# The ends of layers 0, 1 and 2 done in chunks of seven tiles beside the pass that follows, and batch norm as a chunk pipeline

**Trace summary.** The page is one execution under the profiler, slowest core; times in us unless marked ns, Lnnn a source line. Parts: engine busy times, 40 slices in busy tenths (PEclk is TensorE's granted clock), DMA queues, the critical chain, the costliest instruction groups (busy, mean ns, idle before and its releaser), DMA issues. The chain is left out here.

```text
span 8663.5 us, 147672 instructions
## 1 busy us (share of the span) xinstructions
PE 5899.7 (68%) x31217; PEld 4279.6 (49%) x31217; DVE 4445.7 (51%) x11168; ACT 2112.0 (24%) x5293; POOL 5190.2 (60%) x5395
## 2 busy tenths in 40 slices
PE   6556657777448888657288887699955555555554
PEld 5444446666336666446166655344434444344443
DVE  7554444444346666469466666322245555455555
ACT  1112222222235555222155554111100000200000
POOL 2777757777457777327577776000047777277775
PEclk6677767676568888789688888899977777777777
DMA  2000010000133444210043434333333333333334
GB/s 72 2 2 14 14 18 8 8 8 8 27 97 105 107 106 107 49 34 4 14 106 104 105 104 93 121 145 157 145 115 103 104 103 103 72 104 103 104 103 106
DMA packets 605973, 651.18 MB, mean 75 GB/s; under 512 B 442484, under 2 KB 490176, under 8 KB 598848
## 3 DMA queue, kind: packets, MB, share of 16 engines
q0 software_dynamic: 223808, 444.16, 19.9%
q1 hardware_dynamic: 382080, 206.08, 8.1%
HBM read 465.81 MB, written 172.97 MB: 74 GB/s over the span
## 5 line engine op out<-in xcount | busy, mean ns | idle before, releaser
L1822 POOL DMA_INDIRECT sum_rows<-rows,sum_idx x3328 | 3169.6, 952 | 2210.6 <-DMA sum_idx<-c_by_dst_src_rel 971.8
L1887 PE MATMUL sum_ps<-sum_rows,sum_sel 128*128 128x256 f32 x3328 | 1216.6, 545 | 963.3 <-DMA sum_rows<-rows,sum_idx 963.3
L1887 PEld LDWEIGHTS sum_ps<-sum_rows,sum_sel 128*128 128x128 f32 x3328 | 931.8, 287 | 1248.5 <-issue 953.2
L2003 PE MATMUL sum_ps<-sum_rows,sum_sel 128*128 128x264 f32 (+1 forms) x3328 | 1245.0, 506 | 320.6 <-DVE layer_acc L2048 294.7
L1863 DVE TENSOR_TENSOR c_acc<-c_acc,sum_ps 128x256 f32 x1664 | 700.5, 421 | 1027.0 <-PE sum_ps L1887 888.9
L2003 PEld LDWEIGHTS sum_ps<-sum_rows,sum_sel 128*128 128x128 f32 x3328 | 685.6, 236 | 727.0 <-DVE layer_acc L2048 364.8
L388 POOL DMA_INDIRECT slots_by_src<-place_stage,place_idx x784 | 779.4, 994 | 376.3 <-issue 234.3
L388 POOL DMA_INDIRECT slots_by_dst<-place_stage,place_idx x832 | 820.4, 986 | 292.5 <-issue 252.3
L2040 DVE TENSOR_TENSOR sum_rows<-sum_rows 128x256 f32<-128x256 f32 x1664 | 700.9, 422 | 526.8 <-DMA sum_rows<-rows,sum_idx 526.8
L2296 PE MATMUL proj_ps<-proj_w,proj_h_t 128*128 128x512 f32 x1960 | 850.7, 593 | 0.1
L2048 DVE TENSOR_TENSOR layer_acc<-layer_acc,sum_ps 128x264 f32 (+1 forms) x1664 | 708.7, 426 | 253.1 <-issue 146.8
(11 more groups left out here) (357 smaller groups left out, 9055.3 us busy)
## 6 DMA issues: line engine op xcount, KB each, us to landing
rows<-proj_stage SPq DMA_DIRECT2D x49, 2560.0 KB
sum_rows<-rows,sum_idx POOLq DMA_INDIRECT x3328
place_own<-layer_att SPq DMA_DIRECT2D x832, 4.0 KB
slots_by_dst<-place_stage,place_idx POOLq DMA_INDIRECT x832
slots_by_src<-place_stage,place_idx POOLq DMA_INDIRECT x784
sum_own<-layer_pair SPq DMA_DIRECT2D x416, 8.0 KB
sum_own<-layer_pair SPq DMA_DIRECT2D x416, 4.0 KB
rows<-place_rows SPq DMA_DIRECT2D x49, 128.0 KB
```

Source lines behind the costliest of these rows:

```text
L1822: pool.indirect_dma_start(rows[:, j % 2, u, 0:D], None, table_dram, bass.IndirectOffsetOnAxis(ap=idx[:, j, u:u + 1], axis=0)).then_inc(s_g ...
L1887: pe.matmul(ps[:, u % BANKS, 0:D], sel[:, j % 2, u, :], rows[:, j % 2, u, :], start=True, stop=True).then_inc(s_agg, 1)
L2003: pe.matmul(ps[:, BANK0 + u % BANKS, 0:W], sel[:, j, u, :], rows[:, j % 2, u, 0:W], start=True, stop=True).then_inc(s_agg, 1)
```

**Starting point.**

| what | before |
| --- | --- |
| median of 3 runs | 8662.42 us (8661.81 to 8665.27) |
| the profiled execution's own time | 8665.4 us |
| its span in the profile | 8663.5 us |
| granted TensorE clock, mean | 0.771 |
| busy PE, DVE, ACT, POOL | 5899.7, 4445.7, 2112.0, 5190.2 us |
| the last sum of layer 0, 1, 2 starts (DVE, 0.42 or 0.43 us) | 3585.17, 5409.69, 7435.97 us |
| statistics of all 49 tiles (DVE) | 16.10 us |
| add or multiply of 128x1792 with 7 tiles, in `finish` (DVE) | 2018 ns |
| DVE copy of a tile in `project_rows` | 49 of 425 ns |
| `project_rows`: a run of its stores (SPq) | 37 tiles in 50.23 us |
| layer 2: weight load issued, first transposes start | 5462.40, 5479.84 us |
| layer 2: all relation products (PE, `relation_tables`) | 850.7 us busy, 0.1 us idle before them |
| layer 2: its DVE copies to the store's buffer | 169.5 us busy, 668.6 us idle before them |
| layer 2: its stores | 49 of 2560.0 KB |
| memset of `c.acc` behind it (DVE) | starts 6346.1 us, 10.5 us, idle 11.1 us before it |

**Computes.**

```python
h = jnp.maximum(_layernorm(x, axis=-1), 0.0)
x = x + _L0_gnn_ref(h, ...)   # attention, 8 heads; sum / denom; batch norm over the nodes; out + h
h = jnp.maximum(_layernorm(x, axis=-1), 0.0)
x = x + _L1_gnn_ref(h, ...)   # attention, 4 heads; sum / clip(sum of weights, 1e-16) + bias
h = jnp.maximum(_layernorm(x, axis=-1), 0.0)
x = x + _L2_gnn_ref(h, ...)   # h_all = einsum('ni,rio->nro', h, weight), 20 relations; relu(segment_sum)
h = jnp.maximum(_layernorm(x, axis=-1), 0.0)
x = x + _L3_gnn_ref(h, ...)   # affine norm, projection, degree norm; relu(segment_sum + bias)

def _layernorm(x, axis=-1, eps=1e-05):
    m = jnp.mean(x, axis=axis, keepdims=True)
    v = jnp.var(x, axis=axis, keepdims=True)
    return (x - m) / jnp.sqrt(v + eps)
# end of layer 0, on out = sums + bias:
    mean = jnp.mean(out, axis=0)
    var = jnp.var(out, axis=0)
    out = (out - mean) * jax.lax.rsqrt(var + BN_EPS) * gamma + beta
```

**Change tried.** The separate functions `softmax_mean`, `add_nodes`, `layer_norm_stats` and `start_acc` are gone. A class `Updating` does the end of a layer seven tiles at a time in seven slots (scale, add, statistics in four slots, scales of the norm). VectorE does chunk 0 and three slots of chunk 1 ahead of its tile loop and then one slot behind each tile; ScalarE takes each chunk's root. The loops of ScalarE and VectorE in the three passes are written out instead of looped. Batch norm works in seven chunks that TensorE, ScalarE and VectorE hand on to one another, and leaves its gain for the next pass; from chunk 3 on VectorE adds pairs of tiles so that TensorE has fewer. `relation_tables` stores 245 pieces of 512 KB from a ring of seven buffers instead of 49 of 2560 KB from two, loads its weights in the block that also divides and adds, and clears each chunk of `c.acc` after use. `c.acc` keeps one place, with D + 8 columns a tile, for all layers.

```diff
+class Updating:
+
+
+
+    CHUNK = 7
+    AHEAD = 3
...
+    def place(self, j):
+
+        at = j + self.AHEAD + self.CHUNK
+        return None if at >= NT else (at // self.CHUNK, at % self.CHUNK)
...
+    def dve_slot(self, dve, c, k, slot, first, second):
+
+        acc, x = c.acc[:, self.tiles(k), 0:D], c.x[:, self.tiles(k), :]
+        if slot == 0 and first is not None:
+            first(dve, acc, self.tiles(k)).then_inc(self.s_acc, 1)
+        elif slot == 1:
+            if first is not None:
+                dve.wait_ge(self.s_acc, k + 1)
+            second(dve, acc, x).then_inc(self.s_x, 1)
+        elif slot == 2:
+            wait(dve, self.s_scaled, 2 * k)
+            self.dve_rows(dve, c, k, (0, 1))
+        elif slot == 3:
+            self.dve_rows(dve, c, k, (2, 3))
+        elif slot == 4:
+            self.dve_rows(dve, c, k, (4, 5))
+        elif slot == 5:
+            self.dve_rows(dve, c, k, (6,))
+            self.dve_moments(dve, k)
+        elif slot == 6:
+            self.dve_scales(dve, c, k)
+
+    def dve_before(self, dve, c, first, second):
+        dve.memset(self.eps[:, :], EPS).then_inc(self.s_eps, 1)
+        for slot in range(self.CHUNK):
+            self.dve_slot(dve, c, 0, slot, first, second)
+        for slot in range(self.AHEAD):
+            self.dve_slot(dve, c, 1, slot, first, second)
+
+    def dve_beside(self, dve, c, j, first, second):
+        if self.place(j) is not None:
+            k, slot = self.place(j)
+            self.dve_slot(dve, c, k, slot, first, second)
...
+    def act_root(self, act, k):
+        act.wait_ge(self.s_var, k + 1)
+        act.activation(self.std[:, :], self.var[:, :], ACT.Sqrt, bias=self.eps[:, 0:1]).then_inc(self.s_std, 1)
+
+    def act_before(self, act):
+        act.wait_ge(self.s_eps, 1)
+        self.act_root(act, 0)
+
+    def act_beside(self, act, j):
+
+        if self.place(j) is not None and self.place(j)[1] == self.CHUNK - 1:
+            self.act_root(act, self.place(j)[0])
+
+    def act_ready(self, act, j):
+
+        if j % self.CHUNK == 0:
+            act.wait_ge(self.s_scaled, 2 * (j // self.CHUNK) + 2)
...
@@ project_rows @@
                 def body(j, k):
                     wait(act, s_tr, j - 1)
+                    up.act_ready(act, j)
                     hidden_rows(act, c, h, j, k).then_inc(s_h, 1)
                     if started(j, 2):
                         keep(j - 2, k)
-                node_tiles(act, body)
+                    up.act_beside(act, j)
+                up.act_before(act)
+                tiles_in_turn(body)
...
+                def first(dve, acc, tiles):
+                    return dve.tensor_tensor(acc, acc, c.gain[:, :].unsqueeze(1).to_broadcast([P, up.CHUNK, D]), ALU.mult)
+
+                def body(j, k):
+                    turned(j, k)
+                    up.dve_beside(dve, c, j, first, add_rows)
+                up.dve_before(dve, c, first, add_rows)
+                tiles_in_turn(body)
 
...
@@ project_normed @@
-                dve.memset(eps[:, :], EPS).then_inc(s_eps, 1)
+                up.dve_before(dve, c, None, add_positive)
...
+                def body(j, k):
+                    keep(j, k)
+                    up.dve_beside(dve, c, j, None, add_positive)
+                tiles_in_turn(body)
...
@@ softmax_mean and batch_norm_add become divide_and_normalise @@
+def divide_and_normalise(nc, c, name, heads, gamma_dram, bias_dram, gain):
...
+    CHUNK = 7
+    CHUNKS = NT // CHUNK
+    SINGLE = 3
+    HALF = CHUNK // 2
+    assert SINGLE >= 2
+        pairs = s.sb("pairs", [P, 2, HALF, D])
+        sq = s.sb("sq", [P, 2, CHUNK, D])
+        s_b, s_den, s_divided, s_paired, s_sum, s_mean = (
+            s.sem(x) for x in ("b", "den", "divided", "paired", "sum", "mean"))
+        s_dev, s_sq, s_sq_paired, s_sq_sum, s_var, s_std, s_gain = (
+            s.sem(x) for x in ("dev", "sq", "sq_paired", "sq_sum", "var", "std", "gain"))
+
+        def tiles(k):
+            return slice(k * CHUNK, (k + 1) * CHUNK)
+
+        def valid(k, i):
+            return LAST if k * CHUNK + i == NT - 1 else P
             @block.sync
             @block.tensor
+                for k in range(CHUNKS):
+                    pe.wait_ge(s_divided, k + 1)
+                    if k >= SINGLE:
+                        pe.wait_ge(s_paired, k - SINGLE + 1)
+                        for i in range(HALF):
+                            pe.matmul(ps[:, 0, 0:D], c.ones[:, :], pairs[:, k % 2, i, :], start=False, stop=False,
+                                      skip_group_check=True)
+                    for i in range(2 * HALF if k >= SINGLE else 0, CHUNK):
+                        m = valid(k, i)
+                        mm = pe.matmul(ps[:, 0, 0:D], c.ones[0:m, :], c.acc[0:m, k * CHUNK + i, 0:D],
+                                       start=k == 0 and i == 0, stop=False, skip_group_check=True)
+                    mm.then_inc(s_sum, 1)
+                for k in range(CHUNKS):
+                    pe.wait_ge(s_sq, k + 1)
+                    if k >= SINGLE:
+                        pe.wait_ge(s_sq_paired, k - SINGLE + 1)
+                    for i in range(HALF if k >= SINGLE else 0, CHUNK):
+                        if k >= SINGLE and HALF <= i < 2 * HALF:
+                            continue
+                        m = valid(k, i)
+                        mm = pe.matmul(ps[:, 1, 0:D], c.ones[0:m, :], sq[0:m, k % 2, i, :],
+                                       start=k == 0 and i == 0, stop=False, skip_group_check=True)
+                    if k >= SINGLE:
+                        for i in range(HALF):
+                            mm = pe.matmul(ps[:, 1, 0:D], c.ones[:, :], sq[:, k % 2, i, :], start=False, stop=False,
+                                           skip_group_check=True)
+                    mm.then_inc(s_sq_sum, 1)
             @block.scalar
+                for k in range(CHUNKS):
+                    act.wait_ge(s_dev, k + 1)
+                    wait(act, s_sq_sum, k - 1)
+                    act.activation(sq[:, k % 2, :, :], c.acc[:, tiles(k), 0:D], ACT.Square).then_inc(s_sq, 1)
+                act.activation(gain[:, :], gain[:, :], ACT.Sqrt, bias=eps[:, 0:1]).then_inc(s_std, 1)
             @block.vector
+                dve.memset(eps[:, :], EPS)
+                dve.tensor_scalar(den[:, :, :], c.acc[:, :, D:D + H], 1e-16, None, ALU.max).then_inc(s_den, 1)
+                dve.wait_ge(s_den, 1)
+                dve.reciprocal(den[:, :, :], den[:, :, :]).then_inc(s_den, 1)
+                dve.wait_ge(s_den, 2)
+                for k in range(CHUNKS):
+                    acc = c.acc[:, tiles(k), 0:D].rearrange("p t (h d) -> p t h d", h=H)
+                    dve.tensor_tensor(acc, acc, den[:, tiles(k), :].unsqueeze(3).to_broadcast([P, CHUNK, H, D // H]),
+                                      ALU.mult).then_inc(s_divided, 1)
+                    if k >= SINGLE:
+                        t = k * CHUNK
+                        dve.wait_ge(s_divided, k + 1)
+                        wait(dve, s_sum, k - 1 if k >= SINGLE + 2 else 0)
+                        dve.tensor_tensor(pairs[:, k % 2, :, :], c.acc[:, t:t + HALF, 0:D],
+                                          c.acc[:, t + HALF:t + 2 * HALF, 0:D], ALU.add).then_inc(s_paired, 1)
+                dve.wait_ge(s_sum, CHUNKS)
+                dve.scalar_tensor_tensor(out=mean[:, :], in0=ps[:, 0, 0:D], scalar=1.0 / N, in1=bias[:, :],
+                                         op0=ALU.mult, op1=ALU.add).then_inc(s_mean, 1)
+                dve.wait_ge(s_mean, 1)
+                dve.tensor_tensor(mean[:, :], bias[:, :], mean[:, :], ALU.subtract).then_inc(s_mean, 1)
+                dve.wait_ge(s_mean, 2)
+
+                def pair_squares(k):
+                    dve.wait_ge(s_sq, k + 1)
+                    dve.tensor_tensor(sq[:, k % 2, 0:HALF, :], sq[:, k % 2, 0:HALF, :],
+                                      sq[:, k % 2, HALF:2 * HALF, :], ALU.add).then_inc(s_sq_paired, 1)
+                for k in range(CHUNKS):
+                    acc = c.acc[:, tiles(k), 0:D]
+                    dve.tensor_tensor(acc, acc, mean[:, :].unsqueeze(1).to_broadcast([P, CHUNK, D]), ALU.add) \
+                        .then_inc(s_dev, 1)
+                    if k > SINGLE:
+                        pair_squares(k - 1)
+                pair_squares(CHUNKS - 1)
+                dve.wait_ge(s_sq_sum, CHUNKS)
+                dve.tensor_scalar(gain[:, :], ps[:, 1, 0:D], 1.0 / N, None, ALU.mult).then_inc(s_var, 1)
+                dve.reciprocal(gain[:, :], gain[:, :]).then_inc(s_gain, 1)
+                dve.wait_ge(s_gain, 1)
+                dve.tensor_tensor(gain[:, :], gain[:, :], gamma[:, :], ALU.mult).then_inc(s_gain, 1)
+                dve.wait_ge(s_gain, 2)
+                dve.wait_ge(s_dev, CHUNKS)
+                dve.wait_ge(s_divided, CHUNKS)
+
+
...
@@ relation_tables @@
+    PIECES = 7
...
-        stage = s.sb("stage", [P, 2, RELS * D])
```

(116 more changed lines are left out.)

100 lines of the change are left out of this document (47 added, 53 removed).

**Estimate beforehand.** Where the change acts, one engine was taken to work at a time. Net gains of 56 us (layer 0), 68 us (layer 1) and 17 us (layer 2) sum to 141 us: 8521 us, 8488 to 8560 us for 8 in 10.

**After the run.** New time over old: 0.9834, so faster.

| | before | after |
| --- | --- | --- |
| median | 8662.11 us (8660.49 to 8665.27, 4 runs) | 8519.22 us (8517.49 to 8519.78, 4 runs) |
| ratio to before | | 0.9834, 95% interval 0.9817 to 0.9851 |
| span of the profiled execution | 8663.5 us | 8518.0 us |

The page of the kernel after, its span and its engines' busy times. VectorE is as busy as before (4445.7 us), and so are the others: next to no work went away, it moved.

The account below looks back on a forecast made before the run.

Parts of the forecast that it names:

- Batch norm and the earlier start, layer 0: End of layer 0: mean some 18 us earlier, deviations and squares some 25 us, next pass's start a further 32 us.
- The payback in layer 0's pass: Pass after layer 0: updates beside its tiles lengthen it; taken as 19 us, leaving net 56 us for layer 0.
- the two terms: Pass after layer 0: about 8 us updates beside 2.9 us copies against some 9.5 us per seven tiles; 2 us instructions outreach two-tile ring.
- The payback in layer 3's pass: Pass after layer 2: some 12 us paid back from a start 29 us earlier, net 17 us.
- Layer 1: Early weight load brings first transpose 51 us earlier, updates cost nothing in the pass, memset and store wait save 17 us; net 68 us.
- The store risk: Relation pass: 245 stores of 512 KB fall behind TensorE, pass grows by 196 us, kernel ends at 8717 us; slower overall 0.03.

**Why the prediction held, and where two of its steps missed.**

**What made the kernel faster.** Whole-array instructions of one engine at the ends of three layers were taken out of the chain: batch norm's two sums overlap VectorE's passes (most of the 18.0 and 22.2 us gained there), most of gain, add and statistics lies beside the passes that follow, the relation weights load while the layer's end is computed, and the whole-array clearing and most of the wait for the last 2560 KB store are gone (18.6 us together, which no run takes apart). Three runs split this. With all updates done in front of the passes the kernel took 8595.6 us against 8519.2 us, so 76 of the 143 us come from work beside the passes, nearly all of it in layers 0 and 1. With batch norm's pairs of tiles left out, its two stretches took 7.0 us more. With its engines in addition made to wait for one another's whole array, they took a further 23.9 us. The remaining 9.3 us of the 40.2 us gained there are neither overlap nor pairs; most of them lie in the squares, which ScalarE now makes in seven pieces instead of 49.

**Batch norm and the earlier start, layer 0: right, the squares by 3 us too much.** The prediction had the mean 18 us earlier (measured 18.0), the squares 25 us (22.2) and the pass's start a further 32 us (34.3), together 75 us, measured 74.5 us. It reasoned with a seventh of a 13.22 us pass as about 2 us; the rows after have 2.02 us.

An instruction has a price of its own: a single row is 0.13 us longer than a seventh (1.89 us), and in the kernel without pairs seven chunks in a row took 13.64 us where one instruction took 13.22 us, 0.07 us for each of the six more. That agrees with the Trainium skill, "Perfetto Trace Analysis", section Optimizing Scalar/DVE Operations, which puts the overhead of a VectorE instruction on SBUF at about 60 ns and says that the profiled latency of one is about twice that.

**The payback in layer 0's pass: mis-sized.** The prediction took 19 us, for two things: VectorE's 8 us of updates and 2.9 us of copies in seven tiles exceed the 9.5 us that the tiles took, some 8 us over the pass, and 2 us instructions reach past two buffers, which leaves some 11 us for that. Measured: 4.7 us. With all updates in front of the pass it took 62.2 us, so the updates beside it cost 9.8 us, and the rest of the change gives 5.1 us back, which the prediction put at nothing. That is most likely the written-out loops: TensorE waited 7.1 us in 21 pieces for ScalarE's hidden rows before, and 0.3 us with them and no updates beside; but no run isolates them. The step that failed is the adding of the two terms. Seven tiles with a whole chunk beside them took 10.5 to 10.9 us, about the 10.9 us of work that the prediction counted, and 8.8 us with no update beside them. TensorE did wait for VectorE's transposed copy behind each of the ten 2 us instructions, 0.3 to 1.0 us at a time, but these 6.2 us are part of the 9.8 us and do not come on top of the load.

**The payback in layer 3's pass: mis-sized the other way, and for a reason that the prediction did not have.** It took some 12 us and gave no working for them. Measured: 29.2 us, and 31.1 us against the same pass without updates beside it (58.8 us). VectorE was busy for 50 of 91 us, so its load does not explain this. ScalarE waited 21.4 us in six pieces for a chunk's variance before its root, and VectorE takes that variance behind its copy of the tile that ScalarE has only just passed on: each of the six waits empties the pipe. TensorE stood idle for hidden rows for 17.2 us in the same six places, and it was busy 9.6 us longer than before the change (70.73 against 61.14 us), as the granted clock behind such a wait was 0.50 and the products took nearly twice as long there. With the root one tile later ScalarE's waits were 11.7 us, the pass 76.3 us and the kernel 8502.7 us; with root and scales both two tiles later the wait moved to the next chunk's hidden rows (22.5 us) and the pass took 96.3 us; with three more slots of lead on top it took 68.6 us and the kernel 8498.5 us, with the same updates to do. That is 7.9 us longer than before the change, where 12 us were forecast: the step that failed is that the prediction had no wait of ScalarE for VectorE in it. In layer 0's pass the same root waits only 0.3 us in all, because there VectorE takes the transposed copy in the middle of the pipe and is ahead of ScalarE's last step.

Such a wait holds everything that ScalarE has to do next, hidden rows of tiles that need no variance included. That is what the Trainium skill, "PSUM — Partial Sum Buffer", section Engine vs sequencer instructions, says of these engines' queues, that they are strictly first in, first out, and the trace agrees: the hidden rows behind the 3.74 us wait start right after the root, although their own scales had long been there.

**Layer 1: right.** The prediction had 51 us by an early load of the relation weights (measured 51.4), no cost in the relation pass (852.3 against 852.7 us) and 17 us behind it (18.6). Held back by 11.2 us in a single run, the load moved the first transpose by 11.2 us and the kernel by 11.4 us, so it is the load that ends last there: of the 18.7 us from the last sum to the first transpose it takes 17.2. One reading was short: the 69 us of layer 1 and the 43 us of layer 2 before are counted from the stage's first rows, not from the last sum, from which they are 70.2 and 44.0 us.

**The store risk: did not come.** The prediction feared that smaller stores fall behind TensorE, at 21.5 us a tile. The 245 stores of 512 KB landed in 2.6 us (median) and the pass kept its 17.4 us a tile.

**The sum.** The forecast of 8521 us was met to 2 us, but that closeness is luck: two errors cancel, 14 us too much payback in layer 0 and 17 us too little in layer 3. By layers it had 56, 68 and 17 us; measured were 69.8, 70.0 and 1.5 us, and some 4 us more of the two traces' difference lie in stretches that the prediction left at nothing, 5.3 us of gain in layer 1's attention stages among them, whose cause stays open. The overlap in layer 3's pass gained nothing as it was made: with all chunks in front, start and pass together take 106.4 us (47.6 and 58.8), as changed 104.8 us (14.9 and 89.9), and before 106.3 us.

**What to carry to other kernels.**

When a second job is slotted into a software pipeline and two engines exchange something in it both ways, count the lead in tiles, not in us: the exchange must be issued further ahead than the pipe is deep between the two engines, or every exchange empties it. In the one pass where this was varied, three slots of lead took 89.9 us, and six, with root and scales two tiles later, 68.6 us. A busy share does not show this; the waits of the engine at the pipe's head do. Work that moves beside a pass cost nothing here where its engine mostly waits (the relation pass), and 9.8 us where that engine is part of the pipe and busy for most of the time (56.6 of 73 us in layer 0's pass). Bring the loads to the stage's opening; look at what ends last there before shortening anything else.

**What the runs showed that was not expected.**

- Wider squares: ScalarE's squares took 1.70 us for 128x1792 (11.9 us in all) where 49 of 128x256 took 20.2 us in all before. Even with no overlap and no pairs TensorE's sum of them took 23.97 us instead of 33.04 us.
- TensorE lost time twice to each drained pipe. Its products in layer 3's pass, the same 196, had a mean of 452 ns after against 411 ns before; the mean granted clock was 0.86 against 0.95, and four products right behind a wait of 2.99 us took 2.08 us at a granted clock of 0.50 (1.2 GHz) against 1.13 us at 1.00 (2.4 GHz). With the root one tile later TensorE's waits were 1.5 to 1.9 us, and the four products right behind each of the first three still took 1.13 us; behind the fourth they took 1.35 us and the next four 1.91 us.
- The passes with written-out loops and no updates beside them were shorter than the looped ones before, 62.2 against 67.3 us and 58.8 against 60.7 us, at nearly the same busy times of all engines.
